# Layer 0's strip products in sixteen equal portions, with seven strips ahead of the loop

### Which function is being tuned?

```python
def _L0_gnn_ref(feat, Wm, bm, Wn, bn, src, dst):
    ...
    feat_src = feat * (deg_out ** (-0.5))[:, None]
    e = feat_src[src] * feat[dst]
    e_trans = e @ Wm.T + bm
    u_trans = feat_src @ Wn.T + bn
    msg = u_trans[src] + e_trans
    h = jax.ops.segment_sum(msg, dst, num_segments=n)
    rst = h * (deg_in ** (-0.5))[:, None]
    rst = rst + feat @ Wn.T + bn
    return rst
...
x = _layernorm(x + _L0_gnn_ref(x, ...), axis=-1)
x = _layernorm(x + _L1_gnn_ref(x, edge_index, ...), axis=-1)
...
```

### What was edited?

The products of a strip are cut into sixteen portions (three blocks, once four) rather than fourteen. Units 2 to 15 of the next strip take the first fourteen portions, and units 0 and 1 of the strip after that take the last two. VectorE's addition moves accordingly from behind the second marks of a strip to behind the third, also for the strip that was added at the end of each round of the loop. Seven strips now stand ahead of the loop rather than one, and the loop has three rounds of six strips rather than four.

```diff
@@ -417,9 +417,10 @@
 
         def half_strips(eng):
 
-            yield 0, 0, 0, 0
-            with eng.Fori(0, NHS // 6) as i:
-                for n in range(1, 7):
+            for n in range(7):
+                yield n, n % 3, n % 2, n // 3
+            with eng.Fori(0, NHS // 6 - 1) as i:
+                for n in range(7, 13):
                     yield 6 * i + n, n % 3, n % 2, 2 * i + n // 3
 
         def chunks(eng):
@@ -882,12 +883,16 @@
                                               oh_hi[:, k // 2 % 2, at // 2, :, at % 2],
                                               start=t % 4 == 0, stop=t % 4 == 3, skip_group_check=True)
                                 last.then_inc(unit_made, 1)
-                                if k >= 2 and not isinstance(hs, int):
+                                piece = (k - 2) % UNITS
+                                of_h = NH * piece // UNITS, NH * (piece + 1) // UNITS
+                                if k < 2 and not (isinstance(hs, int) and hs < 2):
+                                    sum_strip(hs - 1, (s + 1) % 3, b, *of_h)
+                                if k >= 2 and not (isinstance(hs, int) and hs < 1):
                                     if k == 2:
                                         pe.wait_ge(unit_kept, hs * UNITS + 2)
                                         pe.wait_ge(strip_added, hs)
-                                    sum_strip(hs, (s + 2) % 3, (b + 1) % 2, NH * (k - 2) // (UNITS - 2),
-                                              NH * (k - 1) // (UNITS - 2))
+                                    sum_strip(hs, (s + 2) % 3, (b + 1) % 2, *of_h)
+                        sum_strip(NHS - 1, (NHS - 2) % 3, (NHS - 2) % 2, NH * (UNITS - 2) // UNITS, NH)
                         pe.wait_ge(unit_kept, NHS * UNITS + 2)
                         pe.wait_ge(strip_added, NHS)
                         sum_strip(NHS, (NHS - 1) % 3, (NHS - 1) % 2, 0, NH)
@@ -1356,15 +1361,12 @@
                             tt(oh_hi[:, q % 2, :, :, :], iota_two(CW), across(slot_t, at + NHS * P // TB, CW),
                                ALU.is_equal).then_inc(marked, 1)
 
-                        for q in range(UNITS // 2):
-                            mark(q, q)
-                        with dve.Fori(0, NHS // 6) as i:
-                            for n in range(1, 7):
-                                for q in range(UNITS // 2):
-                                    mark((6 * i + n) * (UNITS // 2) + q, q)
-                                    if q == 1 and n >= 2:
-                                        add_strip(6 * i + n - 2, n % 2)
-                            add_strip(6 * i + 5, 1)
+                        for hs, _, b, _ in half_strips(dve):
+                            for q in range(UNITS // 2):
+                                mark(hs * (UNITS // 2) + q, q)
+                                if q == 2 and not (isinstance(hs, int) and hs < 2):
+                                    add_strip(hs - 2, b)
+                        add_strip(NHS - 2, (NHS - 2) % 2)
                         add_strip(NHS - 1, (NHS - 1) % 2)
                         dve.wait_ge(strip_added, NHS + 2)
                         dve.wait_ge(degrees_in, COLS)
```

### What does the profiler show before the change?

The page is one execution under the profiler, slowest core; times in us unless marked ns, Lnnn a source line. Parts: engine busy times, 40 slices in busy tenths (PEclk is TensorE's granted clock), DMA queues, the critical chain, the costliest instruction groups (busy, mean ns, idle before and its releaser), DMA issues.

```text
span 4453.1 us, 86589 instructions
## 1 busy us (share of the span) xinstructions
PE 3093.6 (69%) x30946; PEld 2551.6 (57%) x30946; DVE 2093.0 (47%) x3804; ACT 1235.6 (28%) x1443; POOL 2416.0 (54%) x2404
## 2 busy tenths in 40 slices
PE   2338888869947999999656666666665665666656
PEld 1338777754436999999644444444444544444446
DVE  6989888540069999999421111111111111111115
ACT  0006666410012222222122323232322222222222
POOL 5200000050027777777467777777777777777762
PEclk6559999859968999999755555555555555555555
DMA  2114333527711111111121111111111111111120
GB/s 99 55 15 172 150 147 146 192 73 309 293 47 23 24 22 22 22 22 22 24 61 40 41 41 41 41 41 41 40 41 40 41 41 41 41 41 41 41 36 15
DMA packets 208601, 299.03 MB, mean 67 GB/s; under 512 B 134677, under 2 KB 163687, under 8 KB 201767
## 3 DMA queue, kind: packets, MB, share of 16 engines
q1 hardware_dynamic: 136456, 219.48, 13.9%
q0 software_dynamic: 72032, 78.00, 9.1%
HBM read 199.10 MB, written 98.20 MB: 67 GB/s over the span
## 4 chain that ended last, share of the span: by engine, by line
POOL 30%; issue 18%; PE 2%; POOLq 0%; ACT 0%; DMA 0%; DVE 0%; ACTq 0%; SPq 0%; DVEq 0%
POOL msg L683 30%; PE psum L1050 1%; PE psum L1043 0%; PE psum L1031 0%; POOL c L720 0%; POOLq L450 0%; ACT x_tb L1171 0%; PE psum L1027 0%; PE psum L1028 0%; PE psum L1059 0%; DMA msg<-table,idx 0%; POOLq L700 0%; ACT s_t L1150 0%; DMA q_parts_dram<-xparts 0%; POOLq L144 0%
## 5 line engine op out<-in xcount | busy, mean ns | idle before, releaser
L683 POOL DMA_INDIRECT msg<-table,idx x2176 | 2156.0, 991 | 731.4 <-issue 689.6
L848 PE MATMUL psum<-onehot,act_in 128*64 128x38 f32 x3232 | 385.4, 305 | 491.2 <-ACT act_in L1136 491.2
L720 POOL TENSOR_TENSOR c<-c,minus_half 128x5 f32<-128x5 f32 (+1 forms) x70 | 89.2, 1288 | 1080.2 <-DVE c L1559 586.2
L1473 DVE TENSOR_TENSOR act_in<-psum,msg 128x512 f32<-128x512 f32 x202 | 139.7, 691 | 1107.8 <-DMA msg<-table,idx 1107.8
L848 PEld LDWEIGHTS psum<-onehot,act_in 128*64 128x64 f32 x3232 | 355.9, 222 | 522.0 <-ACT act_in L1136 522.0
L1133 ACT ACTIVATE onehot_t<-psum 38x1024 bf16<-38x1024 bf16 x202 | 205.4, 1017 | 790.7 <-PE psum L969 790.7
L969 PE MATMUL psum<-ident,onehot 128*38 128x128 bf16 x1616 | 204.4, 306 | 316.9 <-DVE onehot L1468 316.9
L854 PE MATMUL psum<-Wt,edge_sb 128*128 128x256 f32 x808 | 419.3, 674 | 0.0
L1394 DVE TENSOR_TENSOR w_hi<-w_mark,w_parts 128x784 bf16<-128x784 bf16 x792 | 398.5, 556 | 0.0
L1111 ACT ACTIVATE strips_out<-psum 128x784 bf16<-128x784 f32 x400 | 325.8, 823 | 217.2 <-PE psum L881 215.9
L926 PE MATMUL psum<-w_hi,w_lo 128*128 128x98 bf16 x6336 | 341.3, 209 | 38.1 <-DVE w_hi L1394 23.7
(11 more groups left out here) (211 smaller groups left out, 4846.8 us busy)
## 6 DMA issues: line engine op xcount, KB each, us to landing
adj<-strips_out SPq DMA_DIRECT2D x25, 3136.0 KB, 9.9
strips<-adj SPq DMA_DIRECT2D x25, 3136.0 KB, 14.2
msg<-table,idx POOLq DMA_INDIRECT x2176
edge_sb<-in_edge_t SPq DMA_DIRECT2D x202, 128.0 KB, 2.1
table<-tab SPq DMA_DIRECT2D x30, 160.0 KB, 2.0
idx<-in_src_cols SPq DMA_DIRECT2D x272, 4.0 KB
q_win<-q_parts_dram SPq DMA_DIRECT2D x202, 14.2 KB
q_parts_dram<-xparts SPq DMA_DIRECT2D x10, 240.0 KB, 2.4
```

Source lines behind the costliest of these rows:

```text
L683: pool.indirect_dma_start(out=buf[:, t, 0:D], out_offset=None, in_=rows_of, in_offset=bass.IndirectOffsetOnAxis(ap=at[:, t:t + 1], axis=0))\
L848: last = mm(to[b][0:m, :], src[:, t, 0:m], onehot[:, b, t, :], start=t == 0, stop=t == TG - 1)
```

### How fast was the old version?

| | |
|---|---|
| time, median of 3 runs | 4455.38 us (4453.65 to 4456.93) |
| the profiled execution | 4454.94 us, span 4453.1 us |
| PE, VectorE, ScalarE, GpSimd busy in the span | 69%, 47%, 28%, 54% |
| the stage that the change touches | from the first units at 327.2 us to the last ones at 834.4 us |
| line 881 (units) | 3200 matmuls, 219.5 us busy |
| lines 866 and 868 (products) | 1225 recorded matmuls each, 289.6 and 289.4 us busy |
| lines 1355 and 1356 (marks) | 200 each, 1219 and 965 ns mean |

### What was expected?

TensorE and VectorE were taken to alternate in setting the stage's pace, with the whole stage on the path to later layers. Savings of 22 + 15 + 6 - 1.5, about 41 us, gave 4414 us, range 4400 to 4432 us.

### Faster or slower?

Faster: a run takes 1.3% less time than it did.

The changed kernel takes 4394.86 us, median of 4 runs (4394.16 to 4396.31), against 4455.01 us before on the same chip: 60.2 us less, ratio 0.9866, 95% interval 0.9854 to 0.9878.

The account below looks back on a forecast made before the run.

Parts of the forecast that it names:

- VectorE as the pace-setter of a strip: Inside a round, VectorE's sum sets the pace: 17.65 us a strip instead of 18.60, 22 us over some 23 strips.
- The 0.25 us set aside for hand-overs: In each strip's estimate, what lifts VectorE's own sum of 17.4 us to 17.65 us.
- One turn fewer: At the loop's jump back, three rounds have two turns instead of three: 14.7 us saved.
- 3 us saved on each of the two turns left: At the two remaining turns, the addition no longer stands before the jump: 3 us each, 6 us.
- 1.5 us given back at the end: Behind the last strip, the last two portions cost about 1.5 us, partly beside the loads that follow.
- The way to the other side: Six more strips of straight code wait for instructions, 14.7 us each: 88 us lost, about 4502 us; slower given 0.02.

### Why the prediction had the direction right and the size too small

The prediction was 4414 us with a range of 4400 to 4432 us; the kernel takes 4394.86 us. **The main cause of the 60.2 us is idle time taken out of the stage that makes layer 0's strips: about 34 us at the turns of its loop, where both engines stood still, and about 25 us inside the strips, where VectorE waited for TensorE.** Put in step by step, the loop with seven strips ahead took 4455.4 us to 4438.0 us, the later additions to 4420.7 us, and the even portions to 4394.9 us: 17.4, 17.3 and 25.8 us. Of the 1.1 us that a strip became shorter, the even portions gave 0.85 us and the later additions 0.26 us; the rest of both steps lies at the turns.

- **VectorE as the pace-setter of a strip: right, a little small.** Eight marks at 2.02 us and one addition of 1.24 us were to set the pace, with 17.65 us for a strip. It takes 17.48 us in the loop (18.60 before) and 17.40 us in the straight code; VectorE is busy 19.93 of 20 us. The 0.25 us set aside for hand-overs was not needed: 25 us were saved in the strips where 22 were predicted.
- **One turn fewer: right in size.** A turn cost 14.7 us, and with only the loop shortened the straight code showed no wait for its instructions. That run saved 17.4 us: some 10 us of the turn that went, for at the end of the straight code the addition still waited for the last products and kept 4.4 us, and 6 us in the two turns left, which fell to 11.5 us. In the changed kernel that addition has moved too, and the strip before the loop takes 17.4 us like the others.
- **3 us saved on each of the two turns left: the step that failed.** A turn went from 14.7 to 5.0 us, so 9.7 us each, 13 us more in all than predicted. The prediction took only some 3 us off for the addition that no longer stands before the jump (its wait for the last products had been 3.31 us), and left VectorE's 9.87 us of issue, its wait for the loop's code, as the price of a jump. That price is not fixed; three things set it, and how the 9.7 us divide among them was not separated:
  - *When the jump comes.* The strip's store starts as TensorE ends the strip, and for some 9 us it fills the DMA engines (0.93 busy in the first 5 us behind VectorE's last addition). VectorE's code comes by DMA as well. With the old addition in front, VectorE could jump only after the last products, that is just behind the store. With the stores moved away and nothing else, its issue fell from 9.87 to about 5.2 us and the kernel before to 4440.3 us. In the changed kernel the code for a round's first marks had landed by 549.9 us and the store was issued at 553.07 us; holding VectorE back until the store ran brought 7.24 us of issue, a turn of 13.1 us and 4409.9 us.
  - *What it can hide behind.* In the changed kernel nothing stands behind the last marks of a round, and two loads of code ran (547.1 to 549.9 us) before these marks had ended at 550.2 us. With fourteen portions, moving the additions alone took a turn from 11.5 to 8.0 us, the issue from 6.65 to 1.22 us, and 17.3 us from the time.
  - *Where the loop's code lies.* Shifted by 64 small memsets that ran in an idle stretch long before, the unchanged loop of the kernel before lost all but 0.31 us of VectorE's issue, for its later rounds loaded no VectorE code at all; a late load of TensorE's took its place (5.07 us), and the kernel became 14.4 us faster. With only the number of rounds changed, VectorE waited for one load at a turn instead of two. So part of what looks like the gain of fewer rounds hangs on the position of code that the change happened to move. How much of the 17.4 us that is was not separated.
- **1.5 us given back at the end: near.** The last marks start 62.2 us earlier and the profiled execution is 59.7 us shorter, so 2.5 us are given back.
- **The way to the other side, straight code that waits like a turn, did not happen.** Six more strips of it ran at about 17.4 us each.

The Trainium skill, in "Runtime: NRT & Kernel Launch", section "Instruction fetch mechanics", says that an engine's sequencer loads its code in blocks over its own DMA queue ahead of need, and that a taken branch whose target isn't held stops the engine until the block is there. The traces agree for the jump: back at the loop's start VectorE stopped for 9.87 us before and TensorE for 2.64 us after the change, and where no code had to be loaded VectorE's stop was 0.31 us. The six further strips of straight code show no such stop, but loading ahead does not always hide: TensorE's 5.07 us beside the store came in straight code behind the jump. That section of the Trainium skill gives one size of block, 16 KiB; in the kernel before one queue moved 36 packets of 0.29 MB in all, 8 KB each, and the other 77 of 1.26 MB, 16 KB each. The first is VectorE's: 64 memsets in VectorE's program changed its count to 22 and left the other at 77.

The Trainium skill, in "DMA: Bandwidth & Descriptors", section "Queues, rings and completion order", says that a DMA engine takes turns between its queues packet by packet. That fits what the store cost VectorE's two loads: the first came 3.6 us later than with the engines empty and the second another 0.9 us, and they had landed at 589.1 and 592.6 us, while the store's packets ran from 583.8 to 593.3 us.

### What carries over to other kernels?

Before pricing the turn of a loop as a constant, look at what the DMA engines carry at that moment and at what the engine does just before it jumps: here a jump behind plain work hid most of its code load, a jump behind a wait laid it bare, and a large transfer that started at the same moment made it longer. Moving the store or the last wait changed the price of the turn, and so did moving the code. Where two engines hand over through two buffers, spread the second one's extra work evenly over the hand-overs; the strip then cost the slower engine's own sum here, 17.4 us, and no reserve on top.

### What did the runs show of the hardware that was not expected?

- Two loads of VectorE's code one after the other cost 5.24 us with the DMA engines empty and 9.87 us beside a store of 3136 KB.
- VectorE went on to its jump while its last operations still ran, unless a wait followed them: behind four memsets without waits its code was asked for before the last of them ended (load at 553.06 us, end at 553.41 us) and issue was 2.16 us; with waits it was 7.24 us.
- 64 memsets far from the stage changed the kernel's time by 14.4 us and left the loop's later rounds without a load of VectorE's code, while 64 nops changed neither the loads of code nor the time.
